# One core, AdaLN-gated projection and int8 FFN: block 1's diagonal, the loads and one w_in half in another order

## Chip, cores and metric

One NeuronCore of a Trainium2 chip (trn2) runs the kernel; the other cores are idle. The metric is device time in microseconds, median of the runs. All times inside the kernel are microseconds from the start of the profiled span.

## What is computed

x is 64 sequences x 32 channels x 256, read as 2048 rows of 256 values. Cut to what matters:

```python
w = weights[conditions]                       # one 32x32 matrix for each of 64 sequences
h = einsum('bct,bcd->bdt', x, w)              # mix 32 rows of a sequence
xn = (h - mean) * rsqrt(var + eps) * gamma + beta
z, gate = split(xn @ W_in.T, 2)               # 512 + 512 columns
o = z*sigmoid(clip(z)) * softmax(-dt) * silu(clip(gate))
x1 = x + (o @ W_out.T + h)
y = x1 @ W.T + low-rank adapter of the sequence
q = round(y / (absmax(y)/127)); out = x1 + f16(q @ Wq.T * scales + bias)
```

## The kernel before

The 2048 rows are eight blocks of 256 rows (two tiles of 128 partitions). Every float32 matmul operand of the large products is split into a high and a low part of type float32r, and three products are summed (high by high, high by low, low by high). Each engine has one list of steps written out by hand, and they meet through semaphores; nothing is reordered at run time, so a step that waits holds everything behind it on its engine.

A block goes through: mix (TensorE, a block-diagonal matrix `wdiag` times the rows, L318 to L327), statistics (VectorE `head_stats`, then four small GpSimd operations `inverse_std`), `normalise` (ScalarE), `xn_transpose` (TensorE, L329), `xn_affine` and `xn_high` (ScalarE), `xn_low` (VectorE), then four w_in products of 12 passes each: `w_in_gate(b, 0)`, `w_in_z(b, 0)`, `w_in_gate(b, 1)`, `w_in_z(b, 1)`. Each is followed by clip (VectorE), sigmoid (ScalarE), gate multiplication (GpSimd `gate_silu`), `z_silu` and `combine` (VectorE), `o_high` (ScalarE), `o_low` (GpSimd) and the two `w_out` products. After them come the adapter, the projection and the int8 FFN.

Block 0 is done tile by tile at the head of the program (`mix_first`, `normalise_first`, `xn_transpose_first`, `affine_first`, `affine_second`, `xn_high_first`, `xn_low_first`). The diagonals of the first two blocks are built on chip: four gathers on GpSimd (`gather`, L1248) fetch 128 rows of weights each into `wcond`; VectorE spreads tiles 0 and 1 (`diagonal_first`), and GpSimd spreads tiles 2 and 3 in one operation (`diagonal_second`, L1255). Later blocks are filled by SP with eight small copies each (`conditioning`, L242), every one after a register load of its state. The weights `win` come in four loads of 256 KB (pair x gate or z); ScalarE rounds each (`win_high`, L1098), and the rest (`win_low`) is taken by GpSimd for pair 0 (L1244) and by VectorE for pair 1 (L792).

What sets the order around the change: SP waits for `zeroed` and `state_done`, sends two conditioning copies, waits for `gathered` (a GpSimd memset of `issued` behind the fourth gather), and then sends xrow 1, win(1, 0), win(1, 1), wout, xrow 2, six conditioning copies, ident16, wc, la and more. ScalarE's list behind block 0's head is `win_high(1, 0)`, `win_high(1, 1)`, `normalise(1)`, `gate_sigmoid(0, 0)`, `wout_high(1)`, `xn_affine(1)`, `xn_high(1)`, `z_sigmoid(0, 0)`, `wout_high(0)`, `gate_sigmoid(0, 1)`, `la_high`, `z_sigmoid(0, 1)`, `o_high(0, 0)`. TensorE fills gaps of the head with products of zeros (`keep_warm(n)`, 2n passes). The low part of `w_out(0, 0)` (L385) waits for `o_low(0, 0)`; `w_in_z(1, 0)` waits for `combine(0, 0)`.

Of the kernel before, what the change touches and what calls it, by code (L numbers as in the profile page):

```python
# [7 lines left out]
P = 128  # L8
# [3 lines left out]
TILES = 2  # L12
# [25 lines left out]
def build(nc, t_in, out):  # L38
# [6 lines left out]
    with ctx:  # L45
        def sb(name, shape, dt=F32):
            return ctx.enter_context(nc.sbuf_tensor(name, shape, dt))
# [29 lines left out]
        lneps = sb("lneps", [P, TILES])  # L77
        minus1 = sb("minus1", [P, TILES])
        warm = sb("warm", [P, P])
        issued = sb("issued", [P, 1])  # L80
        tabtest = sb("tabtest", [P, 2])
        powtest = sb("powtest", [P, TILES])
        win = sb("win", [P, PAIRS, 2, KD, N])
# [148 lines left out]
        @block.sync  # L232
        def _(sp):
            def row(name):
                return t_in[name].rearrange("(a d) -> a d", a=1)

            def conditioning(b, first=0, stop=TILES * PER_TILE):
                for n in range(b * TILES * PER_TILE + first, b * TILES * PER_TILE + stop):
                    of = sp.value_load(state[0:1, n:n + 1], min_val=0, max_val=STATES - 1)
                    t, j = n // PER_TILE, n % PER_TILE  # L240
                    part = slice(j * CH, (j + 1) * CH)
                    sp.dma_start(wdiag[part, t, part], wcond_dram[of]).then_inc(in_wdiag[b], 16)  # L242

            wcond_dram = t_in["wcond"].rearrange("(s c) d -> s c d", c=CH)
            sp.dma_start(cond[:, :], t_in["cond"]).then_inc(in_cond, 16)
            sp.dma_start(xrow[:, 0], x_dram[0]).then_inc(in_x[0], 16)
            sp.dma_start(win[:, 0, 0], t_in["win"][:, 0, 0]).then_inc(in_win[0][0], 16)
            sp.dma_start(win[:, 0, 1], t_in["win"][:, 0, 1]).then_inc(in_win[0][1], 16)
            sp.wait_ge(zeroed, 1)
            sp.wait_ge(state_done, 1)  # L250
            conditioning(2, 0, 2)
            sp.wait_ge(gathered, 1)
            sp.dma_start(xrow[:, 1], x_dram[1]).then_inc(in_x[1], 16)
            sp.dma_start(win[:, 1, 0], t_in["win"][:, 1, 0]).then_inc(in_win[1][0], 16)
            sp.dma_start(win[:, 1, 1], t_in["win"][:, 1, 1]).then_inc(in_win[1][1], 16)
            sp.dma_start(wout[:, :, :], t_in["wout"]).then_inc(in_wout, 16)
            sp.dma_start(xrow[:, 2], x_dram[2]).then_inc(in_x[2], 16)
            conditioning(2, 2)
            sp.dma_start(ident16[:, :], t_in["ident16"]).then_inc(in_ident16, 16)
            sp.dma_start(wc[:, :, :], t_in["wc"]).then_inc(in_wc, 16)  # L260
            sp.dma_start(la[:, :, :], t_in["la"]).then_inc(in_la, 16)
            sp.dma_start(adapt[:, :], t_in["adapt"]).then_inc(in_adapt, 16)
            sp.dma_start(lb[:, :], t_in["lb"]).then_inc(in_lb, 16)
            sp.dma_start(xrow[:, 3], x_dram[3]).then_inc(in_x[3], 16)
            conditioning(3)
            sp.dma_start(wq8[:, :, :], t_in["wq"]).then_inc(in_wq, 16)
            sp.dma_start(wscale[:, :], row("wscale").broadcast_to([P, D])).then_inc(in_wscale, 16)
            sp.dma_start(fbias[:, :], row("fbias").broadcast_to([P, D])).then_inc(in_fbias, 16)
            for b in range(4, BLOCKS):
                sp.dma_start(xrow[:, b], x_dram[b]).then_inc(in_x[b], 16)  # L270
                conditioning(b)
            for b in range(LAST):
                sp.wait_ge(out_ready, b + 1)
                sp.dma_start(out_dram[b], xrow[:, b]).then_inc(out_done, 16)
            for t in range(TILES):
                sp.wait_ge(out_last, t + 1)
                sp.dma_start(out_dram[LAST][:, t, :], xrow[:, LAST, t, :]).then_inc(out_done, 16)
            sp.wait_ge(out_done, 16 * (LAST + TILES))

        @block.tensor  # L280
        def _(pe):
# [201 lines left out]

            def warm_up():
                pe.wait_ge(warm_set, 1)
                keep_warm(11)

            warm_up()
            mix_first(0)
# [4 lines left out]
            xn_transpose_first(1)  # L494
            decay_transpose()
            mix(1)
            keep_warm(4)
            w_in_gate(0, 0)
            w_in_z(0, 0)
            xn_transpose(1)  # L500
            w_in_gate(0, 1)
            w_in_z(0, 1)
            w_in_gate(1, 0)
            mix(2)
# [111 lines left out]
        def _(dve):  # L616
# [246 lines left out]
            normalise_first(0)  # L863
            normalise_first(1)
            affine_second()
            xn_low_first(0)
            xn_low_first(1)
            decay_columns()
            head_stats(1)
            x_plus_h_first(0)  # L870
            x_plus_h(1)
            gate_clip(0, 0)
            win_low(1, 0)
            win_low(1, 1)
            z_clip(0, 0)
            gate_clip(0, 1)
# [364 lines left out]
        def _(pool):  # L1241
# [79 lines left out]
            def gathers():  # L1321
                pool.wait_ge(idx_done, 1)
                for t in range(EARLY):
                    gather(t)
                nc.gpsimd.memset(issued[:, :], 0.0).then_inc(gathered, 1)

            clear_diagonals()
            first_power()
            gathers()
            inverse_std_first(0)  # L1330
            inverse_std_first(1)
            win_low(0, 0)
            diagonal_second()
            win_low(0, 1)
            inverse_std(1)
            gate_silu(0, 0)
# [98 lines left out]
```

## Time and profile before

| | us |
|---|---|
| median of 3 runs | 134.73 |
| lowest and highest | 134.52, 134.74 |
| the profiled execution | 134.99 |
| its span | 133.2 |
| TensorE busy | 124.4 (93%) |
| VectorE, GpSimd, ScalarE busy | 100.5, 80.6, 73.1 |

The profile is of one execution. Its span is 1.8 us shorter than that execution's time, and that execution is 0.26 us above the median. Matmuls are pipelined, so the distance between the starts of two is what one costs, not its own duration. A float32 matmul of the program shows as two records for the mixes, transposes and fillers. A timeline row gives the start, the duration, how many instructions are merged in it, and in brackets how long the engine was idle before and what released it.

### The profile page before, as it was taken

To read this page: it belongs to the slowest core of one execution; us is meant where nothing else is said; L and a number is where in the kernel's file an instruction comes from. 1 tells how busy PE (TensorE), PEld (TensorE's weight loads), DVE (VectorE), ACT (ScalarE), POOL (GpSimd) and SP (SyncE) were. 2 spreads that over 40 slices of the span, in tenths; PEclk is the share of its full clock that TensorE was granted. 3 is DMA by queue.
4 is the path that set the end of the run, shared out by engine and by line. 5 is a ranking of instruction groups with operands and counts; after the bars stand their busy time and mean duration, and the time that the engine had idled before them with its cause. 6 is when DMAs were issued, how large, how long until landed. Compare 5 with 4: busy or idle time off the path is not lost.

```text
span 133.2 us, 2825 instructions
## 1 busy us (share of the span) xinstructions
PE 124.4 (93%) x964; PEld 119.2 (89%) x964; DVE 100.5 (75%) x233; ACT 73.1 (55%) x137; POOL 80.6 (61%) x95
## 2 busy tenths in 40 slices
PE   6888999999999999999999999999999999999830
PEld 6777999999899999999999999999999999899710
DVE  3166869999996999489498849884997767975573
ACT  1934496938248736376266807781667363813540
POOL 7879458892365494726585846586466855663070
PEclk9999999999999999999999999999999999999995
DMA  3608717201501101103004020000200020002004
GB/s 80 189 14 198 253 42 182 71 6 54 133 3 38 51 6 53 39 4 82 8 5 159 0 79 5 0 0 18 69 0 0 0 79 5 0 0 79 0 0 158
DMA packets 9265, 7.19 MB, mean 54 GB/s; under 512 B 3555, under 2 KB 8483, under 8 KB 9252
## 3 DMA queue, kind: packets, MB, share of 16 engines
q1 hardware_dynamic: 8688, 6.89, 17.8%
q8 instruction: 7, 0.11, 0.3%
q10 hardware_dynamic: 436, 0.07, 0.3%
q0 software_dynamic: 128, 0.07, 0.2%
q14 instruction: 6, 0.05, 0.1%
HBM read 4.93 MB, written 2.10 MB: 53 GB/s over the span
## 4 chain that ended last, share of the span: by engine, by line
PE 82%; DVE 7%; DMA 4%; POOL 3%; issue 1%; ACT 1%; DVEq 0%; POOLq 0%
PE ps_g L286 6%; PE ps_g L347 6%; PE ps_g L287 6%; PE ps_z L287 5%; PE ps_z L347 5%; PE ps_z L286 5%; PE ps_o L286 5%; PE ps_o L287 5%; PE ps_o L385 5%; PE ps_h L325 5%; PE ps_y L454 4%; PE ps_h L332 2%; DMA wcond<-in_wcond,widx 2%; PE ps_y L290 2%; PE ps_a L415 2%; PE ps_y L291 2%
## 5 line engine op out<-in xcount | busy, mean ns | idle before, releaser
L1289 POOL TENSOR_TENSOR o_lo<-o,o_hi 128x512 fp32r<-128x512 f32 x15 | 19.3, 1287 | 22.4 <-ACT o_hi L1066 22.4
L1285 POOL TENSOR_TENSOR gsilu<-gclip,gsig 128x512 f32<-128x512 f32 x16 | 20.7, 1293 | 8.9 <-ACT gsig L1056 8.8
L679 DVE TENSOR_SCALAR gclip<-ps_g 128x512 f32<-128x512 f32 x16 | 11.0, 688 | 10.7 <-PE ps_g L347 10.7
L286 PE MATMUL ps_g<-xnt_hi,win_hi 128*128 128x256 f32 x66 | 17.9, 294 | 0.0
L287 PE MATMUL ps_g<-xnt_hi,win_lo 128*128 128x256 f32 x66 | 17.1, 282 | 0.0
L286 PE MATMUL ps_z<-xnt_hi,win_hi 128*128 128x256 f32 x62 | 17.1, 297 | 0.0
L1056 ACT ACTIVATE gsig<-gclip 128x512 f32<-128x512 f32 x16 | 10.1, 632 | 12.0 <-DVE gclip L679 12.0
L287 PE MATMUL ps_z<-xnt_hi,win_lo 128*128 128x256 f32 x62 | 16.1, 282 | 0.0
L1066 ACT CAST o_hi<-o 128x512 fp32r<-128x512 f32 x15 | 9.3, 619 | 11.8 <-DVE o L703 11.8
L286 PE MATMUL ps_o<-wout_hi,o_hi 128*128 128x256 f32 x60 | 15.7, 292 | 0.0
L1307 POOL TENSOR_TENSOR f<-f,fbias 128x512 f16<-128x512 f32 x7 | 9.0, 1292 | 10.6 <-DVE f L774 10.6
L287 PE MATMUL ps_o<-wout_lo,o_hi 128*128 128x256 f32 x60 | 15.0, 281 | 0.0
L693 DVE SCALAR_TENSOR_TENSOR ps_z<-ps_z,dtw,zsig 128x256 f32<-128x256 f32 x30 | 13.1, 483 | 1.1 <-ACT zsig L1060 0.7
L347 PE MATMUL ps_g<-xnt_lo,win_hi 128*128 128x256 f32 x66 | 13.2, 282 | 0.0
L287 PEld LDWEIGHTS ps_g<-xnt_hi,win_lo 128*128 128x128 f32 x66 | 12.5, 189 | 0.1
L286 PEld LDWEIGHTS ps_g<-xnt_hi,win_hi 128*128 128x128 f32 x66 | 12.4, 188 | 0.1
L347 PE MATMUL ps_z<-xnt_lo,win_hi 128*128 128x256 f32 x62 | 12.4, 282 | 0.0
L287 PEld LDWEIGHTS ps_z<-xnt_hi,win_lo 128*128 128x128 f32 x62 | 11.7, 189 | 0.1
L286 PEld LDWEIGHTS ps_z<-xnt_hi,win_hi 128*128 128x128 f32 x62 | 11.7, 188 | 0.2
L1060 ACT ACTIVATE zsig<-zclip 128x512 f32<-128x512 f32 x15 | 9.5, 631 | 3.7 <-DVE zclip L684 3.7
L287 PEld LDWEIGHTS ps_o<-wout_lo,o_hi 128*128 128x128 f32 x60 | 11.3, 189 | 0.0
L286 PEld LDWEIGHTS ps_o<-wout_hi,o_hi 128*128 128x128 f32 x60 | 11.3, 188 | 0.0
(189 smaller groups left out, 355.1 us busy)
## 6 DMA issues: line engine op xcount, KB each, us to landing
xrow<-in_x SPq DMA_DIRECT2D x8, 256.0 KB, 2.8
out<-xrow SPq DMA_DIRECT2D x7, 256.0 KB, 2.2
win<-in_win SPq DMA_DIRECT2D x4, 256.0 KB, 4.3
wdiag<-in_wcond SPq DMA_DIRECT2D x48, 4.0 KB, 1.5
wout<-in_wout SPq DMA_DIRECT2D x1, 512.0 KB, 6.8
wc<-in_wc SPq DMA_DIRECT2D x1, 256.0 KB, 3.9
out<-xrow SPq DMA_DIRECT2D x2, 128.0 KB, 2.0
la<-in_la SPq DMA_DIRECT2D x1, 128.0 KB, 2.8
```

What stands on the lines that cost most here:

```text
L286: mm(dst, stat[0], mov[0], start=start, stop=False, **kw)
L287: return mm(dst, stat[-1], mov[-1], start=False, stop=False, **kw)
L325: last = mm(bank_h[:, t, :], wdiag[:, TILES * b + t, :], xrow[:, b, t, :], start=True, stop=True)
L347: last = mm(part, win_hi[:, p, half, k, cut], xnt_lo[:, b % 2, k, :], start=False, stop=k == KD - 1)
L679: nc.vector.tensor_scalar(gclip[:, p], bank_g[p][:, :, :], 15.0, -15.0, ALU.min, ALU.max).then_inc(gclip_done[p], 1)
L693: last = nc.vector.scalar_tensor_tensor(out=bank_z[p][:, c, :], in0=bank_z[p][:, c, :], scalar=dtw[:, w:w + 1], in1=zsig[:, p, c, :], op0= ...
L1056: nc.scalar.activation(gsig[:, p], gclip[:, p], ACT.Sigmoid).then_inc(gsig_done[p], 1)
L1060: nc.scalar.activation(zsig[:, p], zclip[:, p], ACT.Sigmoid).then_inc(zsig_done[p], 1)
L1066: nc.scalar.copy(o_hi[:, p], o[:, p]).then_inc(ohi_done[p], 1)
L1285: nc.gpsimd.tensor_tensor(gsilu[:, p], gclip[:, p], gsig[:, p], ALU.mult).then_inc(gsilu_done[p], 1)
L1289: nc.gpsimd.tensor_tensor(o_lo[:, p], o[:, p], o_hi[:, p].bitcast(F32), ALU.subtract).then_inc(olo_done[p], 1)
L1307: nc.gpsimd.tensor_tensor(f16[:, b % 2], f1[:, b % 2], fbias[:, :].rearrange("p (o d) -> p o d", o=1).broadcast_to([P, TILES, D]), ALU.add ...
```

## The change

GpSimd builds block 1's diagonal ahead of both of its win_low steps instead of between them, and signals after the second and after the fourth gather. SP sends xrow 1 and win(1, 0) after the second gather, then one conditioning copy, and after the fourth gather win(1, 1) and wout, another conditioning copy and xrow 2. VectorE copies the decay columns ahead of block 0's low parts, and takes win_low(1, 0) ahead of x_plus_h instead of behind gate_clip(0, 0). TensorE does w_in_gate(0, 1) ahead of block 1's transposes, has 13 instead of 11 fillers at the very start, and none behind mix(1).

```diff
@@ constants @@
-        issued = sb("issued", [P, 1])
+        issued = sb("issued", [P, EARLY // TILES])
@@ SP @@
-            sp.wait_ge(zeroed, 1)
-            sp.wait_ge(state_done, 1)
-            conditioning(2, 0, 2)
             sp.wait_ge(gathered, 1)
             sp.dma_start(xrow[:, 1], x_dram[1]).then_inc(in_x[1], 16)
             sp.dma_start(win[:, 1, 0], t_in["win"][:, 1, 0]).then_inc(in_win[1][0], 16)
+            sp.wait_ge(zeroed, 1)
+            sp.wait_ge(state_done, 1)
+            conditioning(2, 0, 1)
+            sp.wait_ge(gathered, 2)
             sp.dma_start(win[:, 1, 1], t_in["win"][:, 1, 1]).then_inc(in_win[1][1], 16)
             sp.dma_start(wout[:, :, :], t_in["wout"]).then_inc(in_wout, 16)
+            conditioning(2, 1, 2)
             sp.dma_start(xrow[:, 2], x_dram[2]).then_inc(in_x[2], 16)
@@ TensorE @@
-                keep_warm(11)
+                keep_warm(13)
...
             mix(1)
-            keep_warm(4)
             w_in_gate(0, 0)
             w_in_z(0, 0)
+            w_in_gate(0, 1)
             xn_transpose(1)
-            w_in_gate(0, 1)
             w_in_z(0, 1)
@@ VectorE @@
             affine_second()
+            decay_columns()
             xn_low_first(0)
             xn_low_first(1)
-            decay_columns()
             head_stats(1)
+            win_low(1, 0)
             x_plus_h_first(0)
             x_plus_h(1)
             gate_clip(0, 0)
-            win_low(1, 0)
             win_low(1, 1)
@@ GpSimd @@
                     gather(t)
-                nc.gpsimd.memset(issued[:, :], 0.0).then_inc(gathered, 1)
+                    if t % TILES == TILES - 1:
+                        nc.gpsimd.memset(issued[:, t // TILES:t // TILES + 1], 0.0).then_inc(gathered, 1)
...
+            diagonal_second()
             win_low(0, 0)
-            diagonal_second()
             win_low(0, 1)
```

## Rows read from the trace of the kernel before

**Rows 1.** The page, busy time of each engine.

```profile
PE 124.4 (93%) x964; PEld 119.2 (89%) x964; DVE 100.5 (75%) x233; ACT 73.1 (55%) x137; POOL 80.6 (61%) x95
```

**Rows 2.** Waits of TensorE over the span: total, times, longest.

```profile
PE ps_a L415 <- DVE xrow L732: 0.2, 1, 0.2
```

**Rows 3.** Timeline of TensorE: start us, duration us, instruction, count, idle before.

```profile
1.05 5.06 PE L482 MATMUL ps_g<-warm 128*128 128x128 f32 x22 [1.05 <-DVE warm L819]
...
12.60 1.10 PE L325 MATMUL ps_h<-xrow,wdiag 128*128 128x256 f32 x4 [0.55 <-POOL wdiag L1255]
...
14.35 0.36 PE L286 MATMUL ps_g<-xnt_hi,win_hi 128*128 128x256 f32 x1
...
17.45 0.66 PE L332 MATMUL ps_h<-ident,xn 128*128 128x128 f32 x4
...
20.79 0.28 PE L286 MATMUL ps_g<-xnt_hi,win_hi 128*128 128x256 f32 x1
...
22.21 1.02 PE L325 MATMUL ps_h<-xrow,wdiag 128*128 128x256 f32 x4
22.89 0.47 PE L286 MATMUL ps_z<-xnt_hi,win_hi 128*128 128x256 f32 x1
...
25.47 0.73 PE L385 MATMUL ps_o<-wout_hi,o_lo 128*128 128x256 f32 x4
```

**Rows 4.** Timeline of GpSimd (POOL), the head and the first o_lo.

```profile
7.21 1.24 POOL L1248 DMA_INDIRECT wcond<-in_wcond,widx  x1 [0.30 <-issue]
...
10.62 1.27 POOL L1244 TENSOR_TENSOR win_lo<-win,win_hi 128x512 fp32r<-128x512 f32 x1
11.85 0.61 POOL L1255 TENSOR_TENSOR wdiag<-wcond,cols 128x256 f32<-128x256 f32 x1
...
16.07 0.20 POOL L1280 TENSOR_TENSOR shift<-negmean,rstd 128x2 f32<-128x2 f32 x1
...
24.11 1.30 POOL L1289 TENSOR_TENSOR o_lo<-o,o_hi 128x512 fp32r<-128x512 f32 x1 [0.52 <-ACT o_hi L1066]
```

**Rows 5.** Timeline of ScalarE (ACT), block 0's high part to la_hi.

```profile
12.60 0.37 ACT L1031 CAST xnt_hi<-ps_z 128x256 fp32r<-128x256 f32 x1 [0.30 <-DVE ps_z L643]
...
16.38 1.01 ACT L1039 ACTIVATE xn<-ps_h,shift,rstd 128x256 f32<-128x256 f32 x2
...
18.32 1.01 ACT L1046 ACTIVATE ps_h<-ps_h,gb 128x256 f32<-128x256 f32 x2
19.36 0.59 ACT L1052 CAST xnt_hi<-ps_h 128x512 fp32r<-128x512 f32 x1
...
22.59 0.41 ACT L1106 CAST la_hi<-la 128x256 fp32r<-128x256 f32 x1 [1.08 <-DMA la<-in_la]
```

**Rows 6.** Timeline of VectorE (DVE), 13 to 23 us.

```profile
13.74 0.76 DVE L661 BATCH_NORM_STATS2 stats<-ps_h 128x6 f32<-128x256 f32 x2 [0.24 <-PE ps_h L325]
...
15.01 0.68 DVE L670 TENSOR_TENSOR xrow<-ps_h,xrow 128x512 f32<-128x512 f32 x1
...
20.17 0.68 DVE L674 TENSOR_TENSOR xnt_lo<-ps_h,xnt_hi 128x512 fp32r<-128x512 f32 x1
...
22.15 0.68 DVE L703 TENSOR_TENSOR o<-ps_z,gsilu 128x512 f32<-128x512 f32 x1
```

**Rows 7.** Timeline of SP's DMA issues: start, time that the issue took.

```profile
10.79 0.43 SPq L257 DMA_DIRECT2D xrow<-in_x  x1
11.97 5.78 SPq L242 DMA_DIRECT2D wdiag<-in_wcond  x6
17.79 0.43 SPq L259 DMA_DIRECT2D ident<-in_ident  x1
18.26 1.50 SPq L260 DMA_DIRECT2D wc<-in_wc  x1
19.80 0.43 SPq L261 DMA_DIRECT2D la<-in_la  x1
```

**Rows 8.** The gathers' tile: time from an issue's start to its landing.

```profile
DMA to landing us min/median/max: 2.3/2.4/3.2
```

## The prediction

> **What bounds the kernel now.** I read the page first: TensorE is busy for 93% of the span [rows 1]. Then the waits of TensorE: between the start of the steady work and the tail there is one named wait, 0.2 us for a residual sum [rows 2]; all the other named ones stand before 12.6 us or at the very end. Then the timelines of each engine over the first 26 us, because the change only touches that part. In TensorE's rows [rows 3] the reader is to see that work is back to back from 14.35 us on. So the end moves by what TensorE gains at some late point of the head and keeps, no more. The question is therefore not how early the w_in product of block 0 starts, but which other waits stand between it and the steady stretch. I call a w_in half of one pair (12 passes) a quarter; one takes 20.79 to 22.21 us, that is 1.42 us [rows 3].
>
> **The last point that must move.** The low part of the first w_out product starts at 25.47 us [rows 3]. It needs o_lo of block 0, which GpSimd makes from 24.11 to 25.41 us [rows 4]. Its row says that GpSimd sat idle for 0.52 us before it and was released by ScalarE's o_hi. ScalarE was in turn held for 1.08 us by the load of la: la_hi begins at 22.59 us [rows 5], and z_sigmoid(0, 1) and o_high(0, 0) stand behind it in program order, so that o_low starts 24.11 - 22.59 = 1.52 us after la_hi. TensorE's 25.47 is 0.06 us after 25.41: a wait that is hidden by a tie, since its own work filled the time up to it. The order of all these is the same before and after the change.
>
> **Part 1, GpSimd.** The fourth gather is issued from 7.21 to 8.45 us [rows 4], and gathers land 2.3 to 3.2 us after their start [rows 8], so at 9.5 to 10.4 us. GpSimd is free for the diagonal at 10.62 us. Diagonal first (0.61 us, ends near 11.25), then two win_low of 1.23 to 1.27 us each: they end near 12.5 and 13.75, where the first ended at 11.89. The diagonal is ready 1.2 us earlier. Mix(1) on TensorE began at 12.60 after 0.55 us idle [rows 3], so it can begin at 12.05: a gain of 0.55, not 1.2.
>
> **Part 2, TensorE's filler.** keep_warm(4) behind mix(1) goes. w_in_gate(0, 0) then waits for the latest of: mix(1) issued (12.05 plus about 0.95), win_lo near 12.5, dtw (copied before the low parts now, near 12.65), and xnt_hi of tile 1, whose row ends at 12.97 [rows 5]. Start near 13.1 instead of 14.35: 1.25 us. The warm-up at the front gets 26 passes instead of 22; 22 took 5.06 us [rows 3], or at most 0.23 each, so four more end near 7.0, where the diagonal lets mix_first begin at 7.0 anyway. Cost taken 0, bounds 0 and 0.1. If the filled gap makes TensorE's clock rise sooner, the head up to 13 us may gain up to 0.4; it meets the same waits as below.
>
> **Part 3, the quarter ahead of the transposes.** xn_transpose(1) now has three quarters before it, not two. With S = 13.1 they end at S + 3 x 1.42 + about 0.1 = 17.45. Before, xn_transpose(1) started at 17.45 [rows 3]: the gain of 1.25 us has been spent on the quarter moved ahead. Its data: stats of block 1 start at 13.74 [rows 6] and can start near 13.4, as the h bank is ready 0.55 earlier and only xn_low_first(1) is in front. The four small operations on GpSimd end at 16.27 [rows 4], and by the same 0.35 near 15.9; x_plus_h(1) ended at 15.69 [rows 6], minus 0.35, plus a win_low now in front, at the 0.68 of the subtraction of the same shape, xnt_lo [rows 6]: 16.02. normalise(1) can start near 16.1 instead of 16.38 [rows 5]; both end before 17.45. win_low(1, 0) is done near 15.0, long before TensorE asks at 16.0, if win(1, 0) is there; it is issued some 2.9 us earlier. Then the affine step: at 18.32 before, released near 18.15 now, so xnt_hi is ready at 19.8 instead of 19.95 [rows 5].
>
> **Where the quarter goes.** After the transposes TensorE has one quarter fewer, and reaches w_in_gate(1, 0) at 20.79 - 1.42 = 19.37, 1.42 us ahead. It waits for xnt_hi until about 19.85 (0.48 lost), and for xnt_lo: before 20.17 to 20.85 [rows 6], now right behind xnt_hi and without gate_clip(0, 1) in front, to about 20.55. Four high passes take 0.48, so another 0.25 is lost; 0.65 to 0.7 is left. w_in_z(1, 0) needs the combined o of block 0, pair 0: VectorE goes from xn_low at 20.17 to combine at 22.15, ending 22.83 [rows 6], and TensorE began at 22.89. Now this ends 0.3 earlier, 22.5: TensorE starts at 22.57 and is 0.32 ahead. It reaches the low part of w_out at 25.47 - 0.32 = 25.15 and meets o_lo at 25.41: the rest is lost, if la lands when it did.
>
> **Part 4, SP's queue, which decides.** la's issue comes behind the wc issue, which took 1.50 us where loads take 0.43 [rows 7]. The new order of SP: xrow 1 and win(1, 0) leave after the second gather, near 5.9; one conditioning copy fits before the fourth gather; the next wait ends near 8.6 to 8.7 (8.45 plus two memsets of 0.1). Then win(1, 1) and wout, 0.47 each, one conditioning step of 1.09 (six in 5.78 us with their register loads, and a gap to 17.79 [rows 7]), then xrow 2: 8.65 + 0.05 + 0.94 + 1.09 = 10.73, where it stood at 10.79 [rows 7]. The queue behind is unchanged: la leaves at 19.75 to 19.8 and lands 2.8 us later, at 22.55 to 22.6. The bulk loads in front of it finished well before 18 in both. The sum at the low part of w_out is 0.0 to -0.06 us. From there on the engines stand as they stood, and so does the end. The profiled execution took 134.99 us for a span of 133.2; the median is 134.73, 0.26 lower; on the median the forecast is 134.73 - 0.03 = **134.7 us**.
>
> The queue side of the edit costs nothing because loads of 512 KB move in a stretch, 7 to 10 us, in which DMA was nearly idle; what lies beside it are gathers 3 and 4. A conditioning copy that stands behind bulk on SP's own queue is not waited for before 22 us.
>
> **Rivals.** (B) Faster, la comes earlier or isn't the bound. The 1.50 us of the wc issue is 1.07 above the others; the trace doesn't say for what. If the new order escapes it, la lands at 21.5, the wait at o_lo vanishes (an estimate: GpSimd's gate_silu(0, 1), which now starts some 0.2 us earlier, ends near 23.4, and o_lo of 1.30 us near 24.7), and TensorE keeps the 0.32 of above: 134.7 - 0.3 = 134.4; with a combine that comes another 0.3 sooner, 134.1. For it: GpSimd, VectorE and ScalarE are all ahead up to there. Against: the instructions before wc are the same, in nearly the same number. Chance 0.22.
> The Trainium skill (Runtime: NRT & Kernel Launch, Instruction fetch mechanics) says that a sequencer takes its program in blocks of 256 instructions in order. If that is the 1.50 us, it is bound to a place in the program and stays, shifted by the one wait added: the case of the sum. No row here tells whose fetch it was.
> (C) Slower, SP held by the second memset. SP now can't send win(1, 1), wout and the rest until gather 4 is issued. Before, it came to that wait at 10.79 - 4 x 0.47 = 8.9, some 0.3 us after the signal. The gathers' issue times differ by 0.3 each (the fourth 1.24 us), and two of them now run beside 512 KB of loads. From 8.7 us on, each tenth of delay is a tenth at la and at the end; two gathers slower by 0.25 give 135.2. Chance 0.15.
> (D) Slower, the fourth gather lands late, and the diagonal now blocks both win_low behind it on GpSimd. The landings under load and without it differ by 0.9 [rows 8], so 10.5 is the late end, against 10.62 when GpSimd asks. The head has 0.45 us to spare for w_in and more for mix(1); this costs only from a landing at 11.7 on, 135.0 for 12.0. Chance 0.04.
> By the Trainium skill (DMA: Bandwidth & Descriptors, Latency and other measured facts) the memory's latency goes from 0.2 us to 2 us at high load; an estimate from it puts the landing at 11.5, still short of 11.7. The trace shows 0.9 of that 1.8.
> (E) The change does what it says and nothing reaches the end: the sum above. Chance 0.59.
>
> **How the numbers follow.** Likeliest is E, 134.7, itself 134.5 to 134.95 from the uncertainty of SP's arrival. B reaches down to 134.1, C up to 135.2. The range 134.2 to 135.15 leaves out about 2 in 10. A change under 0.2% (0.27 us) can't be told from none here. Faster: most of B plus a tail of E, 0.25. Slower: C and D, 0.18 with a tail of E. Same: 0.57.
>
> **What the new profile would show.** w_in's first pass near 13.1 and xn_transpose(1) near 17.45; new idle time of TensorE before w_in_gate(1, 0), before w_in_z(1, 0), and before the low part of w_out, adding up to some 1.4 us, where there was none; la_hi still released by its load at 22.5 to 22.7; the low part of w_out at 25.4 to 25.5. Wrong, if la_hi starts before 22.3 (then B), if xrow 2 is issued after 11.0 (C), or if the low part starts earlier than 25.3 and the end doesn't follow.

## The result and the profile after

The changed kernel takes 134.06 us (median of 14 runs, the profiled execution too), against 134.84 us for 14 runs of the kernel before taken with it: ratio 0.9938, 95% interval 0.9918 to 0.9959. A second set of 12 runs gave 134.20 us and 0.9960 (0.9933 to 0.9987). One of the 14 runs took 136.98 us at a mean granted clock of 0.971 and is left out of the ratio. The changed kernel is faster by 0.6% and 0.4%; the forecast was no change at 134.7, with 134.2 as the low end.

The span went from 133.2 to 132.3 us. TensorE's timeline of the changed kernel, columns as in [rows 3] (its L299, L327, L334, L288 and L387 are L297, L325, L332, L286 and L385 of before):

```profile
1.05 4.62 PE L484 MATMUL ps_g<-warm 128*128 128x128 f32 x26 [1.05 <-DVE warm L820]
6.96 0.67 PE L299 MATMUL ps_a<-xrow,wdiag 128*128 128x256 f32 x2 [1.29 <-DVE wdiag L622]
...
11.54 1.10 PE L327 MATMUL ps_h<-xrow,wdiag 128*128 128x256 f32 x4
12.77 0.35 PE L288 MATMUL ps_g<-xnt_hi,win_hi 128*128 128x256 f32 x1
...
17.12 0.60 PE L334 MATMUL ps_h<-ident,xn 128*128 128x128 f32 x4
...
19.42 0.39 PE L288 MATMUL ps_g<-xnt_hi,win_hi 128*128 128x256 f32 x1 [0.27 <-ACT xnt_hi L1053]
...
21.20 1.03 PE L327 MATMUL ps_h<-xrow,wdiag 128*128 128x256 f32 x4
22.14 0.39 PE L288 MATMUL ps_z<-xnt_hi,win_hi 128*128 128x256 f32 x1
...
24.62 0.67 PE L387 MATMUL ps_o<-wout_hi,o_lo 128*128 128x256 f32 x4
```

Against [rows 3]: w_in starts at 12.77 instead of 14.35, the transposes at 17.12 instead of 17.45, w_in_z(1, 0) at 22.14 instead of 22.89, and the low part of w_out at 24.62 instead of 25.47. That is 0.85 us, and the span's 0.9 us is this gain kept to the end. The new wait before w_in_gate(1, 0) is there, but is 0.27 us where 0.48 was forecast.

GpSimd, ScalarE and SP of the changed kernel, to be held against [rows 4], [rows 5] and [rows 7]:

```profile
10.78 0.62 POOL L1256 TENSOR_TENSOR wdiag<-wcond,cols 128x256 f32<-128x256 f32 x1 [0.67 <-DMA wcond<-in_wcond,widx]
...
23.19 1.30 POOL L1290 TENSOR_TENSOR o_lo<-o,o_hi 128x512 fp32r<-128x512 f32 x1 [0.17 <-ACT o_hi L1067]
```

```profile
12.06 0.37 ACT L1032 CAST xnt_hi<-ps_z 128x256 fp32r<-128x256 f32 x1 [0.32 <-DVE ps_z L644]
12.33 1.14 ACT L1099 CAST win_hi<-win 128x512 fp32r<-128x512 f32 x2
15.78 1.02 ACT L1040 ACTIVATE xn<-ps_h,shift,rstd 128x256 f32<-128x256 f32 x2 [2.30 <-POOL shift L1281]
...
21.66 0.41 ACT L1107 CAST la_hi<-la 128x256 fp32r<-128x256 f32 x1 [0.72 <-DMA la<-in_la]
```

```profile
11.69 6.41 SPq L242 DMA_DIRECT2D wdiag<-in_wcond  x6
18.14 0.43 SPq L261 DMA_DIRECT2D ident<-in_ident  x1
18.60 0.43 SPq L262 DMA_DIRECT2D wc<-in_wc  x1
19.08 0.43 SPq L263 DMA_DIRECT2D la<-in_la  x1
```

la_hi is still released by its load, but at 21.66 instead of 22.59. The extra 1.07 us in the issue of wc is gone; instead the six copies took 6.41 instead of 5.78 us, 0.63 longer. The diagonal waited 0.67 us for the fourth gather. And the first mix passes took 0.67 us. In the profile of before they took 1.19, in a row that [rows 3] leaves out:

```profile
7.00 1.19 PE L297 MATMUL ps_a<-xrow,wdiag 128*128 128x256 f32 x2 [0.89 <-DVE wdiag L621]
```

These are two things in one comparison that the change does not obviously cause. The experiments take them apart.

A yardstick that runs through them: the **stretch** from the first mix_first pass to the low part of w_out(0, 0). It was 25.47 - 7.00 = 18.47 us before and 24.62 - 6.96 = 17.66 us after. It leaves out how early the first gather happened to land, and TensorE is back to back from its end on.

Two more distances hardly change over the 18 profiles of this case. The time of an execution is the start of the low part plus 109.4 us (109.38 to 109.53) in all of them, so every difference arises ahead of it. And from the start of normalise(1) to the low part it takes 9.06 to 9.12 us in eight profiles with the transposes in their old place, and 8.79 to 8.84 in seven with w_in_gate(0, 1) ahead of them. The other three had something more in between: a fallen clock (b_warm13_la, 9.81), a wait for win_lo (a_nosp_wh, 9.32) and a late la (a_tr_old, 9.25). By this measure the 0.85 us are 0.60 up to normalise(1) (16.38 to 15.78) and 0.25 behind it (9.09 to 8.84).

### The profile page after: what moved, and what is told of

Same layout as the page of the kernel before. It is cut to its first block, busy times and chain, and to the rows that moved or that the text cites. A ratio compares the mean times of both kernels' runs of the same rounds, so it can differ in the third digit from the quotient of the medians.

```text
span 132.3 us, 2818 instructions
## 1 busy us (share of the span) xinstructions
PE 122.4 (93%) x960; PEld 116.4 (88%) x960; DVE 100.5 (76%) x233; ACT 73.1 (55%) x137; POOL 80.9 (61%) x96
## 3 DMA queue, kind: packets, MB, share of 16 engines
q1 hardware_dynamic: 8688, 6.89, 17.6%
## 4 chain that ended last, share of the span: by engine, by line
PE 76%; DVE 6%; POOL 6%; DMA 4%; ACT 4%; issue 2%; DVEq 0%; ACTq 0%; POOLq 0%
PE ps_g L288 5%; PE ps_g L349 5%; PE ps_o L288 5%; PE ps_g L289 5%; PE ps_o L289 5%; PE ps_o L387 5%; PE ps_z L288 5%; PE ps_z L289 5%; PE ps_z L349 5%; PE ps_y L456 4%; PE ps_h L327 4%; DMA wcond<-in_wcond,widx 3%; POOL wcond L1249 2%; PE ps_y L292 2%; PE ps_y L293 2%; PE ps_a L417 2%
## 5 line engine op out<-in xcount | busy, mean ns | idle before, releaser
L288 PE MATMUL ps_g<-xnt_hi,win_hi 128*128 128x256 f32 x66 | 17.9, 294 | 0.4 <-ACT xnt_hi L1053 0.3
L288 PE MATMUL ps_z<-xnt_hi,win_hi 128*128 128x256 f32 x62 | 17.1, 298 | 0.0
L289 PE MATMUL ps_z<-xnt_hi,win_lo 128*128 128x256 f32 x62 | 16.1, 283 | 0.0
L288 PE MATMUL ps_o<-wout_hi,o_hi 128*128 128x256 f32 x60 | 15.7, 292 | 0.0
L1308 POOL TENSOR_TENSOR f<-f,fbias 128x512 f16<-128x512 f32 x7 | 9.0, 1289 | 10.5 <-DVE f L775 10.5
L694 DVE SCALAR_TENSOR_TENSOR ps_z<-ps_z,dtw,zsig 128x256 f32<-128x256 f32 x30 | 13.1, 484 | 1.0 <-ACT zsig L1061 0.7
L349 PE MATMUL ps_g<-xnt_lo,win_hi 128*128 128x256 f32 x66 | 13.4, 284 | 0.0
L288 PEld LDWEIGHTS ps_g<-xnt_hi,win_hi 128*128 128x128 f32 x66 | 12.4, 188 | 1.0 <-ACT xnt_hi L1032 0.5
L288 PEld LDWEIGHTS ps_z<-xnt_hi,win_hi 128*128 128x128 f32 x62 | 11.7, 188 | 0.4 <-DVE o L704 0.3
L289 PEld LDWEIGHTS ps_z<-xnt_hi,win_lo 128*128 128x128 f32 x62 | 11.7, 189 | 0.1
L288 PEld LDWEIGHTS ps_o<-wout_hi,o_hi 128*128 128x128 f32 x60 | 11.3, 188 | 0.0
```

Of the source, the lines that this page charges most:

```text
L288: mm(dst, stat[0], mov[0], start=start, stop=False, **kw)
L289: return mm(dst, stat[-1], mov[-1], start=False, stop=False, **kw)
L349: last = mm(part, win_hi[:, p, half, k, cut], xnt_lo[:, b % 2, k, :], start=False, stop=k == KD - 1)
L694: last = nc.vector.scalar_tensor_tensor(out=bank_z[p][:, c, :], in0=bank_z[p][:, c, :], scalar=dtw[:, w:w + 1], in1=zsig[:, p, c, :], op0= ...
L1308: nc.gpsimd.tensor_tensor(f16[:, b % 2], f1[:, b % 2], fbias[:, :].rearrange("p (o d) -> p o d", o=1).broadcast_to([P, TILES, D]), ALU.add ...
```

## Experiments on la and the loads

**la_hi later, in both kernels.** The same edit to the kernel before (b_la_late) and to the changed one (a_la_late):

```diff
-            la_high()
             z_sigmoid(0, 1)
...
             z_sigmoid(1, 0)
+            la_high()
             o_high(1, 0)
```

> The kernel before, with ScalarE's la_high moved from before z_sigmoid(0, 1) to behind z_sigmoid(1, 0); nothing else. Theory 1 (the 1.50 us issue of wc and the late load of la held ScalarE, and that wait was the last one in the head): z_sigmoid(0, 1) no longer waits for the load and starts near 22.3 instead of 22.9, o_lo ends some 0.5 earlier than 25.41, but TensorE's own work filled the time up to 25.44, so the low part of w_out stays within 0.1 us of 25.47 and the time within 0.2% of before. Rival (the load of la alone cost before the 0.8 us): 0.5 us or more faster.

> The changed kernel with the same move of la_high. Theory 1: the load of la is no longer a bound once wc's issue takes 0.43 us, as TensorE reached the low part of w_out at 24.62 with o_lo there at 24.49; so the ratio to before stays near 0.994 (0.992 to 0.996), 0.0 to 0.1 us faster than the changed kernel. If the long issue comes up in some runs only, this kernel is less spread and up to 0.5 us faster in those.

Measured: b_la_late 134.52 us, ratio 0.9985 (0.9957 to 1.0013); a_la_late 134.16 us, ratio 0.9952 (0.9928 to 0.9975). In b_la_late o_lo starts at 23.54 and the low part at 25.45:

```profile
23.54 1.30 POOL L1289 TENSOR_TENSOR o_lo<-o,o_hi 128x512 fp32r<-128x512 f32 x1
```

```profile
7.08 0.67 PE L297 MATMUL ps_a<-xrow,wdiag 128*128 128x256 f32 x2 [1.73 <-DVE wdiag L621]
7.84 1.19 PE L297 MATMUL ps_y<-xrow,wdiag 128*128 128x256 f32 x2
8.83 1.91 PE L482 MATMUL ps_g<-warm 128*128 128x128 f32 x8
...
25.45 0.64 PE L385 MATMUL ps_o<-wout_hi,o_lo 128*128 128x256 f32 x4
```

o_lo ends 0.6 us before TensorE asks, and TensorE does not come one tenth earlier. In the kernel before la was a tie, not a bound, as the prediction had read it; and the median of the changed kernel shows no cost of it either. The last rows show something else: the second mix and the fillers ran at half the pace of the first mix, and the granted clock of that profile is 0.50 from 7.8 to 11.2 us.

**SP's order alone, and without it.** b_sp is the kernel before with SP's new order and the two signals; a_no_sp is the changed kernel without them.

```diff
+            sp.wait_ge(gathered, 1)
+            sp.dma_start(xrow[:, 1], ...)
+            sp.dma_start(win[:, 1, 0], ...)
             sp.wait_ge(zeroed, 1)
             sp.wait_ge(state_done, 1)
-            conditioning(2, 0, 2)
-            sp.wait_ge(gathered, 1)
-            sp.dma_start(xrow[:, 1], ...)
-            sp.dma_start(win[:, 1, 0], ...)
+            conditioning(2, 0, 1)
+            sp.wait_ge(gathered, 2)
             sp.dma_start(win[:, 1, 1], ...)
             sp.dma_start(wout[:, :, :], ...)
+            conditioning(2, 1, 2)
```

> The kernel before with only the loads between the gathers: the signal after the second and the fourth gather and SP's new order. Theory 1 (the place of SP's long issue depends on the order of SP's list): la lands near 21.7 as in the changed kernel, wc is issued in 0.43 us; TensorE before is full up to 25.44, so the time stays within 0.2% of before. Rival (the new SP order carries the gain, since what is earlier on SP is earlier in the end): ratio 0.994.

> The changed kernel with SP's order and the single signal of before; the diagonal, the third quarter, the copies and the fillers stay changed. Theory 1: wc's issue takes 1.5 us again and la lands at 22.6, so o_lo ends at 25.4 and TensorE gives its gain back before the low part of w_out: time within 0.2% of before, or slower, as win(1, 0) and win(1, 1) land at 13.8 and 15.8 and hold ScalarE before normalise(1). Rival (the gain comes from the TensorE order and the diagonal): ratio 0.994 to 0.997.

Measured: b_sp 134.39 us, ratio 0.9973 (0.9941 to 1.0005), stretch 17.98; a_no_sp 134.54 us, ratio 0.9970 (0.9945 to 0.9995), stretch 18.48. la landed early in a_no_sp (la_hi at 21.78, no wait), so the first half of its expectation is wrong. What it shows is the other half, ScalarE standing on the landing of win(1, 1) ahead of normalise(1), and TensorE behind that:

```profile
16.23 0.62 ACT L1097 CAST win_hi<-win 128x512 fp32r<-128x512 f32 x1 [1.38 <-DMA win<-in_win]
16.75 1.01 ACT L1038 ACTIVATE xn<-ps_h,shift,rstd 128x256 f32<-128x256 f32 x2
```

```profile
17.82 0.66 PE L332 MATMUL ps_h<-ident,xn 128*128 128x128 f32 x4 [0.48 <-ACT xn L1038]
...
25.55 0.64 PE L385 MATMUL ps_o<-wout_hi,o_lo 128*128 128x256 f32 x4
```

So the queue side of the change is worth 134.54 - 134.06 = 0.48 us to the changed kernel, not through la but through win(1, 1), which lands at 8.54 + 3.8 = 12.3 us in it, and through win(1, 0). In the kernel before, once its head is fast, the same order of loads gains nothing that shows: 134.39 with it (b_sp_warm13) and 134.48 without (b_warm13, both below).

**win_high(1, 1) out of the way** (a_nosp_wh): a_no_sp with this on ScalarE.

```diff
-            win_high(1, 1)
             normalise(1)
+            win_high(1, 1)
             gate_sigmoid(0, 0)
```

> The changed kernel with SP's old order, and on ScalarE win_high(1, 1) behind normalise(1). Theory 3 (without the new SP order the changed kernel stands on the landing of win(1, 1) near 16.2, ahead of normalise(1) on ScalarE): normalise(1) starts near 16.2 instead of 16.75, transposes near 17.3, and the time comes 0.2 to 0.4 us below that of a_no_sp (134.5). Rival (the issue of la is what the SP order moves): no change against a_no_sp.

Measured: 134.88 us, ratio 0.9994 (0.9962 to 1.0026), normalise(1) at 16.77: worse than a_no_sp by 0.3. TensorE now waits for win_lo itself:

```profile
PE ps_z L286 <- DVE win_lo L791: 0.6, 1, 0.6
PE ps_h L332 <- ACT xn L1038: 0.3, 1, 0.3
PE ps_g L286 <- DVE win_lo L791: 0.2, 1, 0.2
```

Both late loads bind at more than one place. With win(1, 0) landing at 14.46, VectorE stands in win_low(1, 0) in front of x_plus_h(1), and normalise(1) is late all the same. The expected gain was wrong; that the loads are the bound is what it confirms.

## Experiments on the order of the work

```diff
 # a_tr_old (TensorE)
-            w_in_gate(0, 1)
             xn_transpose(1)
+            w_in_gate(0, 1)
 # a_diag_old (GpSimd)
-            diagonal_second()
             win_low(0, 0)
+            diagonal_second()
             win_low(0, 1)
```

> The changed kernel with xn_transpose(1) ahead of w_in_gate(0, 1) again. Theory 2: normalise(1) ends near 16.8 and TensorE is there at 15.69, so it stands for 1.1 us before the transposes, but xnt_hi then comes 0.3 earlier (19.1 instead of 19.37) and the later waits shrink by as much; sum 0.1 to 0.6 us slower than the changed kernel. Rival (the order of the quarter is what gave the gain): 0.8 us slower, as before.

> The changed kernel with block 1's diagonal between the two win_low on GpSimd again. Theory 2: win_lo(0, 0) at 11.4, diagonal at 12.0, mix(1) at 12.1 instead of 11.54; statistics of block 1 0.5 later, normalise(1) at 16.2 instead of 15.78, transposes at 17.35; end 0.3 to 0.45 us slower than the changed kernel. Rival (other waits hide it): the same time.

Measured: a_tr_old 134.44 us, ratio 0.9967 (0.9945 to 0.9990), stretch 18.05; a_diag_old 134.50 us, ratio 0.9984 (0.9959 to 1.0009), stretch 18.04. Each undone part costs some 0.4 us against 134.06, within what was expected. The rows name the waits that come back:

```profile
16.97 0.66 PE L334 MATMUL ps_h<-ident,xn 128*128 128x128 f32 x4 [1.24 <-ACT xn L1040]
```

```profile
12.05 1.10 PE L327 MATMUL ps_h<-xrow,wdiag 128*128 128x256 f32 x4 [0.55 <-POOL wdiag L1256]
```

The first is a_tr_old: TensorE stands 1.24 us for the normalised block, which the quarter fills in the changed kernel. The second is a_diag_old: mix(1) again half a microsecond late. The parts do not add up: three undone singly cost 0.48, 0.38 and 0.44 us, more together than the whole change. Two further readings say why.

In a_tr_old a part of the cost is la. The long issue fell on wc again (1.56 us), and TensorE, through with its high passes at 24.85 + 0.12 = 24.97, stood for the end of o_lo. Without these 0.17 us the stretch would be 17.88:

```profile
22.27 0.40 ACT L1107 CAST la_hi<-la 128x256 fp32r<-128x256 f32 x1 [1.24 <-DMA la<-in_la]
23.80 1.29 POOL L1290 TENSOR_TENSOR o_lo<-o,o_hi 128x512 fp32r<-128x512 f32 x1 [0.70 <-ACT o_hi L1067]
24.85 0.28 PE L289 MATMUL ps_o<-wout_lo,o_hi 128*128 128x256 f32 x1
25.14 0.76 PE L387 MATMUL ps_o<-wout_hi,o_lo 128*128 128x256 f32 x4
```

And win_low(1, 0) in its new place on VectorE has a price. It runs beside the small operations of block 1's statistics on GpSimd. In the changed kernel the first of these takes 0.56 us, in the kernel before, whose row stands by itself, 0.20:

```profile
13.76 0.67 DVE L793 TENSOR_TENSOR win_lo<-win,win_hi 128x512 fp32r<-128x512 f32 x1
13.92 0.56 POOL L1275 TENSOR_TENSOR vareps<-meanvar,lneps 128x2 f32<-128x2 f32 x1
```

```profile
14.86 0.20 POOL L1274 TENSOR_TENSOR vareps<-meanvar,lneps 128x2 f32<-128x2 f32 x1 [1.18 <-DVE meanvar L665]
```

It takes 0.55 in a_diag_old too. In a_no_sp and a_nosp_wh, where win_low(1, 0) comes later, it takes 0.19, and the fourth operation, `shift`, is the long one (0.38 and 0.64 instead of 0.20). In all four the long operation ends 0.05 to 0.06 us after win_low. So from the start of the statistics to `shift` it is 2.68 us in the changed kernel and in a_diag_old, and 2.32 or 2.33 in the kernel before and in b_sp. This takes back most of the 0.5 to 0.6 us by which mix(1) starts earlier than with the old order and a fast head, and so with the diagonal in its old place normalise(1) comes late. The early win_low(1, 0) can't simply be left out, because w_in_gate(0, 1), ahead of the transposes, starts at 15.69 and needs it; and it needs win(1, 0) early in turn. The quarter, the early win_low, the early loads and the early diagonal pay for each other. No run has the quarter moved and the statistics undisturbed.

## Experiments on TensorE's clock in the head

**Fillers.** b_warm13 is the kernel before with 13 fillers, a_warm11 the changed kernel with 11, b_sp_warm13 the kernel before with 13 and SP's new order.

```diff
-                keep_warm(11)
+                keep_warm(13)
```

> The kernel before with only 13 fillers instead of 11 at the front. Theory 2 (the profile of before was taken with TensorE at half clock until 10.3 us, which is not so in every run, and before is held by the landing of win(1, 1) near 15.8 to 16.2 besides, which sits ahead of normalise(1) on ScalarE): mix_first passes take 0.33 us as in the changed kernel, but normalise(1) stays at 16.3 or later and the time stays within 0.2% of before. Rival (the fillers make the clock rise and that is the gain): 0.5 us faster, ratio 0.996.

> The changed kernel with 11 fillers at the front. Theory 2: the two fillers do little; in some executions the clock is low around 8 to 10 us and the head is 0.5 us later, of which 0.3 to 0.5 reaches the end in those; median 0.0 to 0.3 us slower than the changed kernel, more spread. Rival: the same time as the changed kernel in all runs.

> The kernel before with the loads between the gathers and 13 fillers, in the old order of diagonal, transposes and quarter. Theory 3: 134.3 to 134.4, the stretch at 17.9 to 18.0; what is missing to the changed kernel (0.25 to 0.35 us) is the new order together with the diagonal. Rival (fillers and loads are the whole gain): 134.1.

Measured: b_warm13 134.48 us, ratio 0.9977 (0.9943 to 1.0010), stretch 17.87; a_warm11 134.07 us, ratio 0.9943 (0.9916 to 0.9970), stretch 17.62; b_sp_warm13 134.39 us, ratio 0.9965 (0.9931 to 1.0000), stretch 17.92. The fillers add nothing to the changed kernel. In the kernel before, fillers alone, loads alone and both come out at the same 134.4 to 134.5, and b_warm13's expected hold of normalise(1) at 16.3 was too strict: it started at 16.04. With a fast head the old order of the work has a stretch of 17.9 to 18.0 us, with or without the early loads, and the changed kernel 17.5 to 17.7: that 0.3 us is what the new order gives in itself. All of it lies behind normalise(1). From the first mix to normalise(1) it is 8.80 in b_warm13, 8.86 in b_sp and 8.85 in b_sp_warm13, against 8.82 and 8.74 in the two profiles of the changed kernel; the first profile of before has 9.38.

**A second profile of each kernel, unchanged.**

> The kernel before, unchanged, for a second profile of it. Theory 3 (its executions differ by the head's clock and by the place of SP's long issue): the profile shows either a first mix pass group of 1.19 us and a stretch from there to the low part of w_out of 18.4 us, or 0.67 us and 17.9 us; times spread over 134.3 to 135.1. Rival (every execution has the slow head of the first profile): 1.19 and 18.4 again.

> The changed kernel, unchanged, for a second profile of it. Theory 3: 0.67 us for the first mix and 17.6 us for the stretch, times 133.8 to 134.5. Rival (its fast head was chance): 1.19 and 18.2 or more, with times up to 135.

Measured: before2 134.96 us, stretch 18.33; after2 134.20 us, stretch 17.54. The second profile of before, TensorE's rows, and the windows by microsecond (the third number from the right is the granted clock):

```profile
1.05 4.13 PE L482 MATMUL ps_g<-warm 128*128 128x128 f32 x22 [1.05 <-DVE warm L819]
7.15 0.92 PE L297 MATMUL ps_a<-xrow,wdiag 128*128 128x256 f32 x2 [1.98 <-DVE wdiag L621]
7.92 1.19 PE L297 MATMUL ps_y<-xrow,wdiag 128*128 128x256 f32 x2
8.90 1.92 PE L482 MATMUL ps_g<-warm 128*128 128x128 f32 x8
```

```profile
7.00:8.00 1.00, 0.85 (x3) 0.41 (x3) 0.74 (x4) 0.70 (x2) 0.80 (x1) 0.72 0.10 18
8.00:9.00 1.00, 1.00 (x4) 0.82 (x4) 0.61 (x2) 0.00 (x0) 0.86 (x3) 0.50 0.02 3
9.00:10.00 1.00, 1.00 (x7) 1.00 (x6) 0.82 (x3) 0.00 (x0) 0.74 (x3) 0.50 0.27 63
```

The granted clock is at its lower level, 1.2 GHz (0.50), from inside the first mix (7.4 us) to 10.8 us. TensorE had been idle for 1.98 us before. The first profile of before, which the prediction was made from, shows the same slow pace (1.19 us for two passes, where mix(1) takes 1.10 for four, [rows 3]) though its granted clock reads 1.00: there the clock had not yet risen. Different ways, the same loss: the stretch is 18.3 to 18.5 us in all three such profiles (these two and b_la_late), 17.9 to 18.0 with a fast head.

b_warm13_la (13 fillers, la_hi later) was meant for la:

> The kernel before with 13 fillers and la_high moved behind z_sigmoid(1, 0), with SP's old order. Theory 4 (with a fast head the load of la costs the kernel before up to 0.3 us in the executions that have the long issue before it): 134.3 to 134.4 with no execution above 134.6, 0.0 to 0.15 us under the kernel with 13 fillers alone. Rival (la never matters): the same as with 13 fillers alone, 134.46.

Measured: 134.56 us, ratio 0.9981 (0.9950 to 1.0011): no better than b_warm13, so the median shows no cost of la with a fast head either. Its profile caught a third case:

```profile
12.00 1.80 PE L325 MATMUL ps_h<-xrow,wdiag 128*128 128x256 f32 x4 [0.55 <-POOL wdiag L1255]
13.59 1.91 PE L482 MATMUL ps_g<-warm 128*128 128x128 f32 x8
```

```profile
12.00:13.00 1.00, 1.00 (x3) 0.87 (x4) 0.78 (x3) 0.37 (x1) 1.00 (x1) 0.63 0.55 133
13.00:14.00 1.00, 1.00 (x4) 0.82 (x4) 0.17 (x1) 0.62 (x1) 0.08 (x1) 0.50 0.85 304
14.00:15.00 1.00, 1.00 (x7) 1.00 (x6) 0.97 (x5) 0.00 (x0) 0.04 (x1) 0.50 0.93 349
```

The clock fell at 12.3, after the gaps of 0.76 and 0.55 us in front of mix(1), was back at 15.7, and slowed mix(1), the fillers and the start of w_in: span 133.9, stretch 19.37. b_sp, b_sp_warm13 and a_diag_old have the same gaps, and there it did not fall.

Each timed execution has a mean granted clock. Of 138 executions of the kernel before in the four sets, 41 have 0.981 or less; 22 of these take over 135.5 us, as that profile would, and the others 134.7 to 135.2. The other 97 have a median of 134.67. Of the 12 executions of before2, the same kernel, 6 have so low a clock. Of 26 executions of the changed kernel one has, and the rest have medians of 134.06 and 134.20; two of them took 135.2 at an ordinary mean clock, and no profile shows why.

**A forced slow head.** One filler at the front instead of 11 or 13, in the kernel before (b_cold), the changed one (a_cold), and b_sp (b_sp_cold):

```diff
-                keep_warm(11)
+                keep_warm(1)
```

> The kernel before with one filler (2 passes) at the front, so that TensorE idles from 1.5 to 7 us and its clock is low for the passes of mix_first in every execution. Theory 3 (half of the measured gain is that the profile, and about half of the timed executions, of before had a slow clock around 7 to 10 us): from the first pass of mix_first to the low part of w_out(0, 0) takes 18.4 to 18.5 us as in the profile of before, against 17.9 with a fast head; times near the upper part of before's, 134.9 to 135.2, and the group of executions near 134.4 is gone. Rival (the head's clock is absorbed by loads): times as before.

> The changed kernel with one filler at the front. Theory 3: the same stretch takes 18.1 to 18.2 us (17.6 with a fast head), time 134.5 to 134.7, so about 0.3 to 0.4 us under b_cold, the gain that the order of the work gives in itself. Rival (the new order takes no harm from a slow head): 134.1.

> The kernel before with the new SP order and one filler at the front. Theory 3 (a slow head costs the kernel before 0.5 us whatever the loads do): stretch 18.4 us, time 134.9 to 135.1. Rival (with the loads early a slow head is made good later, which is why the kernel with the SP order and 11 fillers had no execution between 134.8 and 135.5): stretch 18.0, time 134.5.

Measured: b_cold 135.12 us, ratio 1.0028 (1.0006 to 1.0050), stretch 18.42; a_cold 135.06 us, ratio 1.0008 (0.9979 to 1.0037), stretch 18.75; b_sp_cold 135.12 us, ratio 1.0008 (0.9985 to 1.0031), stretch 18.91. a_cold missed its expectation of 134.5 to 134.7. The first passes of b_cold are those of the first profile, at the same pace:

```profile
7.07 1.19 PE L297 MATMUL ps_a<-xrow,wdiag 128*128 128x256 f32 x2 [5.23 <-DVE wdiag L621]
...
25.49 0.65 PE L385 MATMUL ps_o<-wout_hi,o_lo 128*128 128x256 f32 x4
```

The profiles of a_cold and b_sp_cold have the passes at half pace for about 1 us longer, as the next four fillers show, first in b_cold, then in a_cold:

```profile
11.06 0.66 PE L482 MATMUL ps_g<-warm 128*128 128x128 f32 x4
```

```profile
10.99 1.06 PE L484 MATMUL ps_g<-warm 128*128 128x128 f32 x4
```

So normalise(1) starts 9.93 us after the first mix in a_cold and 9.79 in b_sp_cold, against 9.35 in b_cold. Behind normalise(1) a_cold takes 8.82 us and b_cold 9.07: there the gain of the order is the same as with a fast head. Whether it reaches the time can't be told. The medians are 0.06 us apart and the means 0.19 (135.03 and 135.22), in 12 executions each that spread over 1.3 us (134.51 to 135.78) and 1.0 us (134.85 to 135.87). That the order gives nothing with a slow head is not shown, and neither is the 0.3 to 0.4 that was expected.

## Why the prediction was wrong

**The steps that failed.** The sum put the low part of w_out at 25.41; it started at 24.62, 0.79 us earlier. Two steps of the prediction make up the difference.

The first is the last step of Part 4, la. la was to leave at 19.75 to 19.8, behind a wc issue of 1.50 us, and through la_hi and o_lo to hold TensorE from 25.15 to 25.41. la left at 19.08, la_hi started at 21.66, o_lo was ready at 24.49, and TensorE did not wait. That is 0.26 us.

The second is TensorE's own arrival, forecast at 25.15 and 0.53 us too late. Of this, 0.32 is the start of normalise(1) (16.1 forecast, 15.78 measured), and 0.21 the way from there to the low part (9.05 forecast, 8.84 measured: xnt_hi was ready 0.1 sooner after normalise(1), and w_in_z(1, 0) with the high passes of w_out took 2.48 us, not 2.58). The 0.32 go with the clock of TensorE in the head. The chain was worked out from one profiled execution with a slow head and carried over to the median by its distance of 0.26 us. With a fast head normalise(1) starts 8.7 to 8.9 us after the first mix, in the kernel before (b_warm13, b_sp, b_sp_warm13) as in the changed one; in the execution of the first profile it took 9.38. So the 0.32 are a balance: the head's pace is worth 0.56, and the 0.28 that the sum gave to the new order up to normalise(1) (16.38 to 16.1) did not come. The trace had it: mix_first's 1.19 us for two passes against mix(1)'s 1.10 for four. The prediction gave a sooner rise of the clock "up to 0.4" and then put it at nothing, as it "meets the same waits as below".

How much of the kernel before's median is slow heads stays open (see below): its 138 executions have a median of 134.82, and with 13 fillers or early loads, whose profiles have a fast head, it is 134.4 to 134.5. Even against that the changed kernel, at 134.1 to 134.2, is some 0.3 us faster, so a better basis alone would not have saved the forecast of no gain from the order.

**Part 1, the diagonal.** Forecast mix(1) at 12.05, measured 11.54, with a fast head. The fourth gather landed 3.3 us after its start, near 10.6, just beyond the 2.3 to 3.2 of [rows 8]; TensorE was free only at 11.5. Right in kind. The sum lets this gain end in nothing, while undoing the diagonal alone costs 0.44 us. Block 1's statistics started at 12.81 (forecast 13.4), but the small operations on GpSimd ended 2.88 us later, not 2.5: the operation that runs beside win_low(1, 0) was not in the sum. Two errors partly cancelled here.

**Part 2, w_in's start.** 13.1 forecast, 12.77 measured. The 26 filler passes cost nothing, as said; a_warm11 shows it.

**Part 3, the quarter.** The transposes at 17.45 forecast, 17.12 measured, earlier by the same 0.33 as w_in. That the quarter takes the gain of the start and gives it back as an arrival 1.4 us ahead at w_in_gate(1, 0) was right. But of that, 0.75 us was kept at w_in_z(1, 0), not 0.32: with the head fast, xnt_hi (19.37 instead of 19.8) and combine (ending 22.08 instead of 22.5) came 0.4 earlier than forecast. The quarter in its old place costs 0.38 by the median of a_tr_old, of which 0.17 in its profile is la.

**Part 4, SP.** xrow 2 was issued at 10.51 (forecast 10.73), the la load at 19.08 (19.75 to 19.8). The sum kept the 1.50 us of wc's issue as a fixed cost. The same program shows it at another place each time: 1.50 us at wc in the first profile of before, 1.24 at la in the second, 0.63 within the copies in the changed kernel. a_tr_old has it at wc again, la_hi at 22.27, and there o_lo is the last wait (low part at 25.14, o_lo's end at 25.09). The Trainium skill (Runtime: NRT & Kernel Launch, Instruction fetch mechanics) has a sequencer's program come in blocks of 256 instructions, from which the prediction reasoned that the delay could be bound to a place in the program. These profiles do not bear it out, as the delay changes its place in one and the same program; what it is stays open. So la is no fixed bound: it was late in the first profile of before and in a_tr_old, and on time in the changed kernel's. What SP's order does move is win(1, 0) and win(1, 1), which the sum did not have. The landing of win(1, 1) at 9.84 + 6.0 = 15.84 us stood ahead of normalise(1) and went unseen, as it fell together with the shift's end at 16.27 in the slow head. In the kernel before it costs nothing that shows with a fast head either (b_warm13, 8.80 us to normalise(1)); the changed kernel without the early loads loses 0.48 us.

**The rivals.** B is what the profile of the changed kernel shows: la_hi before 22.3, no wait at o_lo, and TensorE keeps what it has gained; with combine 0.4 us sooner, B's own 134.1 is the measured time. Its reason does not hold. It is not the new order of SP that spares la: with the old order la_hi starts at 21.25, 21.45 and 21.57 in b_warm13, b_cold and before2. B's price is right in part by luck, since it did not count the head's clock. C did not occur: SP passed its second signal after 0.3 us and ran ahead of its old times. D came near: the fourth gather landed 0.9 us later beside the loads (9.7 and 10.6), still 1.1 us before 11.7. The Trainium skill (DMA: Bandwidth & Descriptors, Latency and other measured facts) gives 0.2 us and 2 us at high load, from which the estimate let the landing grow by 1.8 us; gathers 3 and 4 here went from 2.3 and 2.5 to 3.6 and 3.3 us, by 1.3 and 0.8.

**What stays open.** Of the 0.7 us between the medians, 0.3 is the order at equal clock (stretch 17.9 against 17.6, all of it behind normalise(1)). The rest goes with the clock and with loads in time: the share of low-clock executions, 41 of 138 against 1 of 26, accounts for 134.82 against 134.67, 0.15 us. The remaining 0.25 us lies between the kernel before with a normal mean clock, 134.67, and the same with 13 fillers or early loads, 134.4; which of its executions are slow in the head without a low mean clock could not be told from the times. The changed kernel has no idle gap before mix(1), where [rows 3] had 0.55 us, and it has the early loads; each of the two goes with fewer low-clock executions. With the gap and the old loads they are 14 of 48 beside the 41 of 138 (before2, b_la_late, b_warm13, b_warm13_la), with the gap and early loads 3 of 36 (b_sp, b_sp_warm13, a_diag_old), without the gap and with the old loads none of 24 (a_no_sp, a_nosp_wh). How either could act on the clock is not shown.

## What to carry to other kernels

Before an argument on tenths of a microsecond is carried from one profile to the median, look whether the profile's clock in the head is typical: compare the time per pass at two places of it, and take a second profile. A tie of several waits (here normalise(1) on a load, on statistics and on the transposes) hides each of them; price a moved load against what stands behind its landing on the engine that consumes it, not only against the wait that the profile names. When the single undoings of several parts cost more together than the whole change, look for the price that one part pays for another (here a win_low beside GpSimd's statistics, paid by an earlier diagonal). And look for a distance that is the same in all profiles: the start of one late step plus 109.4 us gave every time of this case, and the distance from normalise(1) to it told the two orders apart at any clock.

## What was unexpected of the hardware

- TensorE's clock in the head takes several courses in the kernel before, with or without two more fillers or early loads: risen before the first mix (passes of 0.67 us for two), not risen until 10.5 us (1.19), risen and fallen again at 7.4 us after 1.98 us of idleness, or, with 13 fillers, fallen at 12.3 us after gaps of 0.76 and 0.55 us, which other executions pass without a fall. Stretches of 17.9, 18.47, 18.33 and 19.37 us go with them.
- The granted clock reads 1.00 in the first profile of before while passes run at half pace. Time per pass tells it, the row of the clock does not always.
- An indirect gather beside 512 KB of loads on another queue lands 0.8 to 1.3 us later (2.3 and 2.5 us before, 3.6 and 3.3 after).
- An SP issue that takes 0.4 to 1.1 us longer than its like turns up between 12 and 20 us in 10 of the 18 profiles, at wc, la, ident or within the six copies.
- A GpSimd operation on 128x2 values that takes 0.20 us took 0.38 to 0.64 us where VectorE's 128x512 win_low ran at the same time, and ended 0.05 to 0.06 us after it, in four profiles looked at.
